# Two more heads of the query projection in seven products, keys and values two groups at a time, and the reload of turned output moved to ScalarE's queue

**Profiler page.** One profiled execution on the slowest core, in us unless ns is written; L12 is line 12 of the kernel. 1 busy time (PEld: TensorE's weight loads), 2 busy tenths in 40 slices (PEclk: granted clock), 3 DMA queues, 4 the chain that ended last, 5 costly groups with the idle time before them and its releaser, 6 DMA issues.

```text
span 1764.2 us, 39048 instructions; the slowest of 8 cores (1755.2 to 1764.2 us)
## 1 busy us (share of the span) xinstructions
PE 1710.2 (97%) x13512; PEld 1144.4 (65%) x13512; DVE 994.6 (56%) x1993; ACT 725.5 (41%) x1147; POOL 137.2 (8%) x265
## 2 busy tenths in 40 slices
PE   6999999999999999999799999999999999999996
PEld 2444555555555555555458888888565788888853
DVE  0399965555555555554254443443774755656567
ACT  2455356666667767676622111111573100010134
POOL 2101000000000000000000000001010101010100
PEclk9999999999999999999999999999999999999999
DMA  9994665555454554537944555568996666565866
GB/s 148 170 160 71 166 122 85 100 83 104 74 97 73 103 94 80 104 56 160 184 75 87 100 117 116 98 117 192 305 232 112 113 114 116 107 111 99 178 239 253
DMA packets 126893, 225.58 MB, mean 128 GB/s; under 512 B 43760, under 2 KB 80752, under 8 KB 124912
## 3 DMA queue, kind: packets, MB, share of 16 engines
q0 software_dynamic: 37008, 125.91, 44.5%
q1 hardware_dynamic: 89696, 97.17, 18.5%
HBM read 295.95 MB, written 44.06 MB: 193 GB/s over the span
## 4 chain that ended last, share of the span: by engine, by line
PE 85%; DMA 10%; DVE 1%; issue 1%; ACT 1%; POOL 0%; SPq 0%; DVEq 0%; ACTq 0%; POOLq 0%
PE ps L1020 32%; PE ps L816 19%; PE ps L949 8%; PE ps L895 7%; PE ps L872 6%; PE ps L734 5%; DMA XO<-xt 3%; DMA ATS<-ON 2%; DMA XQR<-xq 2%; DMA AT<-ON 2%; PE ps L775 2%; DMA RING<-wo 1%; PE ps L1081 1%; PE ps L840 1%; PE ps L831 1%
## 5 line engine op out<-in xcount | busy, mean ns | idle before, releaser
L1259 ACT ACTIVATE PRB<-ps,ST 128x512 bf16<-128x512 f32 (+2 forms) x640 | 411.1, 644 | 219.2 <-PE ps L872 214.0
L1020 PE MATMUL ps<-RING,SX 128*128 128x256 bf16 x3072 | 341.9, 273 | 0.0
L1020 PEld LDWEIGHTS ps<-RING,SX 128*128 128x128 bf16 x3072 | 300.6, 98 | 34.8
L895 PEld LDWEIGHTS ps<-KV,PRB 128*128 128x128 bf16 x2304 | 184.0, 98 | 160.9 <-issue 13.5
L816 PE MATMUL ps<-XO,RING 128*128 128x512 bf16 x960 | 264.5, 379 | 0.1
L895 PE MATMUL ps<-KV,PRB 128*128 128x129 bf16 x2304 | 237.6, 221 | 10.2 <-DVE PRB L1627 6.5
L872 PE MATMUL ps<-QT,KV 128*128 128x512 bf16 (+3 forms) x768 | 230.3, 327 | 0.1
L816 PE MATMUL ps<-TQ,RING 128*128 128x512 bf16 x720 | 198.1, 379 | 0.0
L1765 DVE TENSOR_TENSOR RING<-RING 128x2048 bf16<-128x2048 bf16 x96 | 111.0, 1218 | 67.2 <-PE ps L1020 67.2
L1020 PE MATMUL ps<-RING,X3T 128*128 128x256 bf16 x1152 | 132.1, 273 | 0.0
L816 PEld LDWEIGHTS ps<-XO,RING 128*128 128x128 bf16 x960 | 87.9, 98 | 66.7 <-issue 6.6
(11 more groups left out here) (210 smaller groups left out, 1884.6 us busy)
## 6 DMA issues: line engine op xcount, KB each, us to landing
RING<-wq POOLq DMA_DIRECT2D x64, 512.0 KB, 7.0
RING<-wo POOLq DMA_DIRECT2D x64, 512.0 KB, 7.5
RING<-wb POOLq DMA_DIRECT2D x64, 512.0 KB, 8.1
u<-SPL SPq DMA_DIRECT2D x40, 256.0 KB, 8.2
out<-OUT SPq DMA_DIRECT2D x17, 512.0 KB, 3.1
XT<-xt POOLq DMA_DIRECT2D x16, 512.0 KB, 24.6
XQR<-xq SPq DMA_DIRECT2D x16, 512.0 KB, 15.4
STG<-xq SPq DMA_DIRECT2D x16, 512.0 KB, 15.3
```

What stands on the lines that cost most here:

```text
L895: ins = e.matmul(out=self.bk(b, PVO[blk], 129), lhsT=self.PRB[:, pb + off + 128 * k:pb + off + 128 * k + 128], rhs=self.KV[g % 2][:, vt:vt ...
L1020: ins = e.matmul(out=self.bk(b, 0, 256), lhsT=lhs, rhs=self.RING[:, col:col + 256], start=(what in ("M2", "M1", "P5") and j == 0), stop=(j ...
L1259: e.activation(out=self.PRB[:, pb:pb + tot], in_=self.bk(J % 2, 0, tot), func=AF.Exp, bias=self.st(24 + h % 3), scale=ISQ).then_inc(self.s ...
```

**Timings so far.**

| what | value |
| --- | --- |
| median of three runs | 1765.45 us (1764.1 to 1936.48) |
| the profiled execution | 1765.74 us, span of its slowest core (7) 1764.2 us |
| spans of the eight cores | 1763.0, 1755.2, 1763.4, 1755.2, 1763.2, 1759.5, 1755.9, 1764.2 us |
| TensorE busy | 1710.2 us, 97% of the span; granted clock 0.994 |
| VectorE busy | 994.6 us, 56% |
| ScalarE busy | 725.5 us, 41% |
| chain that ended last | TensorE 85%, DMA 10%, VectorE 1% |

**Reference program.**

```python
# layer norms have no weights; x is 4 x 2048 x 4096 in f32
q = (layernorm(x) @ Wq.T)                 # 32 heads of 128
kc, vc = layernorm(x) @ Wk_down.T, layernorm(x) @ Wv_down.T     # latents, 256 columns each
k, v = kc @ Wk_up.T, vc @ Wv_up.T         # 8 groups of 128; four heads share a group
attn = softmax(causal(q @ k.T / sqrt(128)))
x = x + layernorm((attn @ v) @ Wo.T)
h = layernorm(x)
base = h @ W_base.T + b_base              # and two of eight low-rank experts of rank 16
x = x + layernorm(base + experts(h))
```

**Change tried.** Heads 0 and 1 become pair 0 of sixteen, with all seven products ahead of the keys (`pe_q` and `dve_q` go). For it T3 and T4 are computed ahead of the last strip's statistics; T4 is computed again in attention, since the keys of two places are written over it. The last strip's latents are written in four pieces with products, S sums and two query halves between them (`dve_last_out`), and S1 and S2 of pair 0 and its kept products have places of their own. Half of the next pair, now pair 1, is done behind the keys. Keys and values are raised for two groups at a time, values by matmuls of 256 columns instead of 128. The four reloads of turned output are asked for by ScalarE within attention. The diff, cut to its core (renamed places and shifted indices are left out):

```diff
@@ -22 +22 @@
-PAIRS = 15
+PAIRS = 16
 PRODUCTS = ("A11", "A12", "S2", "S1", "S3", "S4", "A22")
-UP_GROUPS = (7, 6, 5, 4, 3, 2, 0, 1)
+UP_GROUPS = (6, 7, 4, 5, 2, 3, 0, 1)
 UP_PLACE = (2, 3, 0, 1, 2, 3, 0, 1)
@@ -190 +188 @@
         self.QSB = at("QSB", 512, F32, K + 51264)
+        self.QS0 = at("QS0", 4096, BF16, K + 57792)
+        self.QSA0 = at("QSA0", 512, F32, K + 66016)
+        self.QSB0 = at("QSB0", 512, F32, K + 68064)
+        self.QSC0 = at("QSC0", 512, F32, K + 70112)
         self.ATS = at("ATS", 1024, BF16, K + 53312)
...
         self.SQ = at("SQ", 4096, BF16, K + 65536)
-        self.KV = [at(f"KV{i}", KVC, BF16, K + off) for i, off in enumerate((57792, 66016, 32768, 40992))]
+        self.KV2 = [at(f"KVV{i}", 2 * KVC, BF16, K + off) for i, off in enumerate((57792, 32768))]
         self.AT = at("AT", 32768, BF16, K)
@@ -302 +304 @@
     def k_src(self, place, pr):
-        return self.KV[place][:, 512 * pr:512 * (pr + 1)]
+        return self.kv(place, 512 * pr, 512)
+
+    def kv(self, place, off, n):
+        off += KVC * (place % 2)
+        return self.KV2[place // 2][:, off:off + n]
     def v_dst(self, place, kc):
-        return AP(self.KV[place], 2048 + 129 * kc, [[KVC, 128], [129, 4], [1, 128]])
+
+        return AP(self.KV2[place // 2], 2048 + 129 * kc, [[2 * KVC, 128], [KVC, 2], [129, 2], [1, 128]])
+
+    def v_src(self, b):
+
+        return AP(self.PP[b // 2], 512 * (b % 2), [[1024, 128], [128, 2], [256, 2], [1, 128]])
@@ -321 +332 @@
+        if name in ("S1", "S2") and p == 0:
+            off = 0 if name == "S1" else 2048
+            return self.QS0[:, off:off + 2048]
         if name in ("S1", "S2"):
-            slot = 2 * (p % 2) + (0 if name == "S1" else 1)
+            slot = 2 * (1 - p % 2) + (0 if name == "S1" else 1)
         else:
@@ -460 +474 @@
             self.load_unit(e, q)
-        e.wait_ge(self.s_lat, 4)
+        e.wait_ge(self.s_prod, 7)
+        e.wait_ge(self.s_pe, 6)
+        e.wait_ge(self.s_lat, 5)
         for k in range(4):
-            e.memset(AP(self.KV[k], 2048 + 128, [[KVC, 128], [129, 16], [1, 1]]), 1.0).then_inc(self.s_vones, 1)
+            e.memset(AP(self.KV2[k // 2], KVC * (k % 2) + 2048 + 128, [[2 * KVC, 128], [129, 16], [1, 1]]), 1.0).then_inc(self.s_vones, 1)
         e.wait_ge(self.s_up, 64)
         for name in ("A21", "A22", "A11", "A12"):
-            self.load_unit(e, pair_unit(1, name))
-        for p in range(2, PAIRS):
+            self.load_unit(e, pair_unit(2, name))
+        for p in range(3, PAIRS):
             e.wait_ge(self.s_sm, 4 * (p - 2) + 3)
@@ -569 +585 @@
-        e.wait_ge(self.s_upa, 4 * (i + 1))
-        e.wait_ge(self.s_upv, 4 * (i + 1))
+        e.wait_ge(self.s_upa, 8 * (i // 2 + 1))
+        e.wait_ge(self.s_upv, 8 * (i // 2 + 1))
         e.wait_ge(self.s_vones, 4)
-        e.dma_start(out=self.kv_h[UP_GROUPS[i]], in_=self.KV[UP_PLACE[i]][:]).then_inc(self.l_kvs[UP_PLACE[i]], 16)
+        e.dma_start(out=self.kv_h[UP_GROUPS[i]], in_=self.kv(UP_PLACE[i], 0, KVC)).then_inc(self.l_kvs[UP_PLACE[i]], 16)
...
         e.wait_ge(self.s_pv, 4 * NU * (g - 1))
-        e.dma_start(out=self.KV[g % 2][:], in_=self.kv_h[g]).then_inc(self.l_kvl[g % 2], 16)
+        e.dma_start(out=self.kv(g % 2, 0, KVC), in_=self.kv_h[g]).then_inc(self.l_kvl[g % 2], 16)
@@ -601 +617 @@
         n = 8 if r < 3 else 4
+        for k in range(3):
+            e.wait_ge(self.l_ats[k], 16 * (8 * r + n))
+        e.wait_ge(self.s_prod, 7 * (PAIRS - 1) + (4, 3, 7, 7)[r])
+        if r == 3:
+            e.wait_ge(self.s_qev, 4 * PAIRS)
+            e.wait_ge(self.s_norm, 30)
         e.dma_start(out=self.AT[:, 8192 * r:8192 * r + 1024 * n],
@@ -621 +643 @@
                 self.park_turned(e, h, 0)
-            if h == 27:
-                for n in range(3):
-                    e.wait_ge(self.l_ats[n], 16 * 16)
-                e.wait_ge(self.s_prod, 7 * (PAIRS - 1) + 3)
-                self.reload_turned(e, 1)
-                e.wait_ge(self.s_prod, 7 * (PAIRS - 1) + 4)
-                self.reload_turned(e, 0)
-        for n in range(3):
-            e.wait_ge(self.l_ats[n], 16 * 28)
-        e.wait_ge(self.s_prod, 7 * PAIRS)
-        self.reload_turned(e, 2)
-        e.wait_ge(self.s_qev, 4 + 4 * PAIRS)
-        e.wait_ge(self.s_norm, 30)
-        self.reload_turned(e, 3)
         for h in range(28, 32):
@@ -798 +793 @@
             if k == 0:
-                if p == 0:
-                    e.wait_ge(self.s_qev, 2)
-                else:
+                if p > 0:
                     e.wait_ge(self.s_pe, 6 * p)
...
                 if p > 0:
-                    e.wait_ge(self.s_qev, 4 + 4 * p)
+                    e.wait_ge(self.s_qev, 4 * p)
             else:
@@ -813 +806 @@
                 e.wait_ge(self.s_tq, {2: 8, 4: 12, 6: 16}[k])
+            if p == 1 and k == 6:
+                e.wait_ge(self.s_tq, 20)
         ins = e.matmul(out=self.bk(self.q_bank(p, k)), lhsT=self.q_left(p, name)[:, 128 * c:128 * (c + 1)], rhs=self.q_right(k, c),
...
     def pe_up(self, e):
-        e.wait_ge(self.s_lat, 4)
+        e.wait_ge(self.s_lat, 5)
         e.wait_ge(self.l_wku, 32)
...
             b = UPB[n % 4]
-            g, m = UP_GROUPS[n // 8], n % 8
+            g, m = UP_GROUPS[2 * (n // 16) + n % 16 // 4 % 2], n % 16
             if n >= 4:
                 e.wait_ge((self.s_upa, self.s_upv)[n % 2], (n - 4) // 2 + 1)
-            if m < 4:
+            if m < 8:
                 for jj in range(2):
                     ins = e.matmul(out=self.bk(b), lhsT=self.WKU[:, 1024 * jj + 128 * g:1024 * jj + 128 * (g + 1)],
-                                   rhs=AP(self.LAT, 2048 * m + 256 * jj, [[8192, 128], [1024, 2], [1, 256]]),
+                                   rhs=AP(self.LAT, 2048 * (m % 4) + 256 * jj, [[8192, 128], [1024, 2], [1, 256]]),
                                    start=(jj == 0), stop=(jj == 1))
...
             else:
-                for i in range(4):
-                    kc = 4 * (m - 4) + i
+                g = UP_GROUPS[2 * (n // 16)]
+                for i in range(2):
+                    kc = 2 * (m - 8) + i
                     for jj in range(2):
                         col = 1024 * (kc // 2) + 256 * (2 + jj) + 128 * (kc % 2)
-                        ins = e.matmul(out=self.bk(b, 128 * i, 128), lhsT=self.LAT[:, col:col + 128],
-                                       rhs=self.WKU[:, 2048 + 1024 * jj + 128 * g:2048 + 1024 * jj + 128 * (g + 1)],
+                        ins = e.matmul(out=self.bk(b, 256 * i, 256), lhsT=self.LAT[:, col:col + 128],
+                                       rhs=self.WKU[:, 2048 + 1024 * jj + 128 * g:2048 + 1024 * jj + 128 * (g + 2)],
                                        start=(jj == 0), stop=(jj == 1))
...
             if n == 58:
-                e.wait_ge(self.s_qev, 3)
                 self.pe_norms(e, 0, 2)
...
             if n == 8:
-                e.wait_ge(self.s_qev, 4)
                 self.pe_norms(e, 1, 3)
...
                 self.pe_largest(e, 1, 3)
-            self.pe_pair(e, 0, n)
+            self.pe_pair(e, 1, n)
@@ -913 +907 @@
         e.wait_ge(self.s_cen, 2)
-        for h, banks in ((0, (4, 5)), (1, (2, 3))):
-            for n in range(64):
-                self.pe_q(e, h, n, banks)
-                if h == 0 and n == 16:
-                    self.pe_spread(e, 3)
+        for n in range(112):
+            self.pe_pair(e, 0, n)
+            if n == 16:
+                self.pe_spread(e, 3)
         self.pe_up(e)
@@ -928 +921 @@
                     self.pe_largest(e, h + 1, 7)
-                p, st = divmod(J + NU, 2 * NU)
+                p, st = divmod(J + 3 * NU, 2 * NU)
                 if p < PAIRS:
@@ -1233 +1226 @@
     def act_attention(self, e):
-        e.wait_ge(self.s_lat, 4)
+        e.wait_ge(self.s_lat, 5)
         for n in range(0, 64, 2):
-            b, place, m = UPB[n % 4], UP_PLACE[n // 8], n % 8
+            b, place, m = UPB[n % 4], UP_PLACE[2 * (n // 16) + n % 16 // 4 % 2], n % 16
             e.wait_ge(self.s_up, n + 1)
-            if n >= 32 and m == 0:
+            if n >= 32 and m in (0, 4):
                 e.wait_ge(self.l_kvs[place], 16)
-            if m < 4:
-                e.activation(out=self.k_src(place, m), in_=self.bk(b), func=AF.Copy).then_inc(self.s_upa, 1)
+            if m < 8:
+                e.activation(out=self.k_src(place, m % 4), in_=self.bk(b), func=AF.Copy).then_inc(self.s_upa, 1)
             else:
-                e.activation(out=self.v_dst(place, 4 * (m - 4)), in_=AP(self.PP[b // 2], 512 * (b % 2), [[1024, 128], [128, 4], [1, 128]]),
-                             func=AF.Copy).then_inc(self.s_upa, 1)
+                e.activation(out=self.v_dst(place, 2 * (m - 8)), in_=self.v_src(b), func=AF.Copy).then_inc(self.s_upa, 1)
             if n >= 48:
@@ -1258 +1250 @@
                          scale=ISQ).then_inc(self.s_exp, 1)
+            if J in (28 * NU, 28 * NU + 4, 29 * NU, 29 * NU + 2):
```

(121 more changed lines are left out.)

**Estimate beforehand.** The later of TensorE and VectorE was taken to bound the start of the keys, with 19.3 us more VectorE work ahead of the last latents; 1765.5 + 13 - 1 - 6 = 1771.5 us, range 1761 to 1781.

**After the run.** Slower: a run takes 0.59% more time than it did.

The changed kernel takes 1774.51 us (median; 1774.01 to 1779.16), the kernel before 1764.78 us in the same session. The ratio is 1.0059, with a 95% interval of 1.0046 to 1.0071: slower by 8 to 13 us. The profiled execution took 1774.05 us, the span of its slowest core (0) is 1772.5 us; the spans of the cores are 1764.4 to 1772.5 us, where they were 1755.2 to 1764.2 us. In some executions of any of these kernels the cores of a die (four of the eight) ran slower at a lower granted clock: every ratio leaves such executions out, the medians do not.

What follows compares the result with a forecast made beforehand.

Steps and rivals of the forecast that it cites:

- 13 us lost: Start of the keys: the last latents ready near 209 us, so keys start there, not at 196.5 us; 13 us lost.
- 1 us gained: Stage of keys: four T3 operations, each costing TensorE about 0.6 us, give way to three S operations; 1 us gained.
- I count 6 us of the 9.9 us: End of attention: reloads asked for by another queue end some 4 us earlier, saving 6 us of TensorE's 9.9 us stall.
- Sixteen pairs end at the same unit of attention: Attention: sixteen pairs of heads end at the same unit as fifteen did; no time gained or lost was counted.

**Why the prediction was right on the direction and off in three terms.**

The forecast was 1771.5 us, 6 us more than before, in a range of 1761 to 1781; the median measured is 1774.51 us, 8 to 13 us more, which is inside the range.

**The main cause.** The forecast said that the keys start once both TensorE and VectorE are through with the work ahead of them, near 197 us before, and that the change puts 19.3 us more of VectorE's work ahead of the last write of the latents and takes 3.5 us from TensorE. That was the mechanism. VectorE works from the first T1 to the last LAT practically without a gap, the last LAT ends 16.1 us later than before, and the keys, which had 5.0 us to spare behind it, start 11.3 us later. With T3 and T4 left out, 9.25 us of VectorE's work, the keys start 8.7 us earlier and the kernel takes 1766.5 us, ratio 1.0005; with the same work in another order the keys start no earlier and the ratio stays at 1.0051. The 16 matmuls saved appear nowhere: TensorE stood still for 8.0 and 4.5 us in that stage.

**"13 us lost".** It was 11.3 us from the first T1 on. The forecast put the last latents near 209 us; they ended at 207.35 us, 1.6 us sooner. Single operations had the forecast's lengths (1.22 us for an S, 0.69 us for an emptied product), but in a row many begin before the last has ended: four T's take 4.63 us, starting 1.14 us apart, and a product's 0.69 us costs about 0.60 us of the row. So T3 and T4 took 9.1 us for 9.4 counted, the four S 4.7 for 4.9, the products and query halves 4.2 for 5. The Trainium skill, page "VectorE: DVE Perf Modes", section "The perf-mode tier table", gives 1,224 ns for a two-input bf16 operation on 2,048 elements. The single S operations of this trace, 1.22 us, agree.

**"1 us gained" in the stage of keys.** It was 0.8 us lost (45.08 against 44.24 us from the first key to the first score, medians). The count of stalls was right: three waits of 0.5 us where there had been four. What was missing is the price of the wait ahead of the stage: TensorE came out of it at a granted clock of 0.61 over 4.4 us, and the first 16 matmuls took 5.30 us and not 3.6 us. The forecast had no term for that. Two runs leave little else: with keys and values two groups at a time alone, and no wait ahead, the stretch took 44.1 us; and with T3 and T4 put behind S1 and S2, where every core waited 3.0 us, it took 43.8 to 43.9 us on the four cores whose clock stayed at 1.00 and 44.8 to 45.9 us on the four whose clock fell. A wait of 8.0 us among the products of pair 0 was followed by 3.8 us at 0.50; that cost nothing, as TensorE waited again ahead of the keys. The Trainium skill, page "TensorE: Matmul & The Clock Gate", section "What's actually happening", says that "the default state is throttled, and activity releases the throttle". The trace agrees, with a granted clock of 1.00 before the first wait, 0.50 after it and 1.00 again from 187.5 us on.

**"I count 6 us of the 9.9 us" at the end of attention.** The right mechanism, about half the size. The waits for VectorE did shrink (on core 0 from 10.3 to 3.0 us), but 3.1 us of waits for the reload and the weights came in their place. The scores took 3.6 us less in the median of the cores (5.2 us between the slowest two), and what follows them 1.4 us more (1.7), for which the forecast had no term. With the reloads moved to ScalarE and nothing else changed, the kernel before gained 2.3 us (0.5 to 4.1): its scores took 3.1 us less and what follows 2.0 us more. That loss behind the scores stands in all five kernels with the move (867.6 to 869.5 us, against 865.9 to 866.2 us in the three without); its cause stays open. The forecast let reloads and weights end some 4 us earlier and so meet the transposes less. With the move alone the weights were indeed asked for at 848.0 instead of 853.0 us, but the same reloads, weights and transposes still met. The Trainium skill, page "DMA: Bandwidth & Descriptors", section "Issuing engines are not separate DMA queues", says that transfers asked for by several engines run on the same 16 DMA engines. The new waits for reload and weights are in keeping with it.

**"Sixteen pairs end at the same unit of attention"** and the rest of attention held within 1 us: with the reload back on SyncE, the scores of the changed kernel took 652.9 us against 651.9 us before.

That the total came out near the forecast is in part luck, as the errors partly cancel. Between the slowest cores: 1.7 us less at the keys, 1.85 us more from the first key to the first score, 0.8 us less gained in the scores, 1.7 us more behind them, and 0.4 us less ahead of T1: 8.3 us for the 6 us forecast. It lies within the 8 to 13 us of the ratio.

**What to carry to other kernels.**

Trading TensorE's work for another engine's pays only where that engine has room: here 3.5 us of matmuls were bought with some 18 us of VectorE's work in a stage where VectorE was busy for 92% of the time (28.1 of 30.5 us). Ask for each added operation whether it stands ahead of the write that the next stage waits for, and how long that write is ready before it is used (5.0 us here). If the total ahead of that write is the bound, another order only moves the wait, as the run with S1 and S2 ahead of T3 and T4 showed. A new wait of TensorE's can cost more than its length, so allow for slow matmuls behind it too: here 0 to 3 us. And a stall removed at one place can come back in part at another: time the whole kernel, and not only the stage.

**What the runs showed of the hardware.**

- After a TensorE wait of 4.5 us at a granted clock of 1.00 throughout, the next 4.4 us ran at 0.61, and 16 matmuls of 128x512 took 5.30 us for 3.62 us. After 8.0 us of standing still (mean clock 0.82) 3.8 us ran at 0.50. The clock's fall can come after the wait has ended.
- Waits of one length don't have one price. In one execution all eight cores waited 3.0 to 3.1 us at the same place; on four the matmuls behind it ran at a granted clock of 1.00, on the others 16 of them took 5.0 to 6.6 us (granted clock 0.68 over 4.4 us on core 6, the least slowed).
- DMA transposes of turned output suffer beside other transfers. In the kernel before, the 44 transposes between 400 and 700 us took a median of 5.2 us to landing. The seven between 780 and 840 us, beside 4 MB of reloads and 2 MB of output weights, took 10.3 us, and the twelve between 840 and 900 us, beside 3 MB of reloads and 4 MB of output weights, 8.5 us, the longest 17.7 us.
